# Relative-position attention of a one-core Trainium2 kernel: one packed query in place of two, keys packed by ScalarE's DMA queue, value products of four heads together

### What is the reference?

```python
q = (xn @ Wq.T + bq).reshape(b, t, h, dh)
k = (xn @ Wk.T + bk).reshape(b, t, h, dh)
v = (xn @ Wv.T + bv).reshape(b, t, h, dh)
p = (pos_emb @ Wpos.T).reshape(2 * t - 1, h, dh)
content_score = jnp.einsum('bthd,bshd->bhts', q + u_bias, k)
pos_score = jnp.einsum('bthd,phd->bhtp', q + v_bias, p)
pos_score = _rel_shift(pos_score)
score = (content_score + pos_score) / math.sqrt(dh)
attn = jax.nn.softmax(score, axis=-1)
ctx = jnp.einsum('bhts,bshd->bthd', attn, v).reshape(b, t, d)
return ctx @ Wout.T + bout
```

### What was edited?

- One packed query instead of two. The query with u_bias (QQ) serves both products. The rotated query needs q + v_bias, so three contraction rows of ones are added under the query (75 rows instead of 72), and under the position weights three rows with the bf16 parts of (v_bias - u_bias) times these weights, made once before the first layer (`attn3_weights_dve`, `attn3_weights_pe`, `split_weights`).
- ScalarE issues the key operand's store (behind head 6) and load (behind head 8) on its own DMA queue, and waits for the store ahead of the load. SyncE keeps the query's store and loads.
- `pv_pe` runs for every fourth unit and makes four heads in four groups of 32 columns; the transposed exponentials get 8 buffers instead of 4.

```diff
-            a3_qkp = half_scratch("a3_qkp", [P, NQ, 3, H3, T])
+            a3_pos = sb("a3_pos", [KA3, 2, H3, D], BF16)
+            a3_qkp = half_scratch("a3_qkp", [P, NQ, 2, H3, T])
-            a3_pT = scratch("a3_pT", [P, 4, TQ, T])
+            a3_pT = scratch("a3_pT", [P, 8, TQ, T])
-            NPK = 16 * (2 * SPLITS + 1)
+            NPK = 16 * (SPLITS + 1)
...
             def attn3_weights_dve(dve):
-                for i in range(2):
-                    nc.vector.tensor_tensor(b3[:, i:i + 1], bcol3[:, 0:1], bcol3[:, 2 + i:3 + i], ALU.add)
-                nc.vector.tensor_scalar(b3[:, 2:3], bcol3[:, 1:2], SC3, None, ALU.mult).then_inc(a3_w, 1)
+                nc.vector.tensor_tensor(b3[:, 0:1], bcol3[:, 0:1], bcol3[:, 2:3], ALU.add)
+                nc.vector.tensor_scalar(b3[:, 1:2], bcol3[:, 1:2], SC3, None, ALU.mult).then_inc(a3_w, 1)
+                nc.vector.tensor_scalar(a3_shift[:], table[:, C_HEAD:C_HEAD + H3], bcol3[:, 3:4], None, ALU.mult)\
+                    .then_inc(a3_shifted, 1)
+                dve.wait_ge(a3_shifted, 1)
+                nc.vector.scalar_tensor_tensor(a3_shift[:], table[:, C_HEAD:C_HEAD + H3], bcol3[:, 2:3], a3_shift[:],
+                                               ALU.mult, ALU.subtract).then_inc(a3_shifted, 1)
+                dve.wait_ge(a3_turned_shift, 1)
+                nc.vector.tensor_scalar(shift_row[:], bank[0:H3, 4, 0:D], -1.0, None, ALU.mult)\
+                    .then_inc(a3_shifted, 1)
+
+            def attn3_weights_pe(pe):
+                pe.wait_ge(a3_shifted, 2)
+                nc.tensor.matmul(bank[0:H3, 4, 0:D], a3_shift[:], w3["pos"][:], start=True, stop=True)\
+                    .then_inc(a3_turned_shift, 1)
+                pe.wait_ge(a3_shifted, 3)
...
             def attn3_pos_pool(pool):
                 pool.wait_ge(consts_loaded, 16 * len(loads))
+                split_weights(w3["pos"][:], pos_rest[:], pos_split, a3_pos_made, pool)
+                pool.wait_ge(a3_shifted, 3)
+                split_weights(shift_row[:], shift_rest[:], shift_split, a3_shift_made, pool)
...
             def first_act(b, ks):
...
-                    nc.scalar.wait_ge(a3_kept.sem, (s * NQ + b) * 48 + 48)
                     for k in ks:
+                        a3_kept[k].wait_free(nc.scalar, s, 16 * (b + 1))
                         nc.scalar.activation(a3_split[:, k, 0, :], cols(k), ACT.Identity, bias=b3[:, k:k + 1])\
                             .then_inc(a3_x1.sem, 1)
...
             def pack_sync(b):
...
-                    for k in (QV, QU, KK):
-                        a3_x3.wait(nc.sync, s, 3 * b + ORDER.index(k) + 1)
-                        nc.sync.dma_start(packed_dram[b, k].rearrange("i p t -> p i t"), a3_split[:, k, :, :])\
-                            .then_inc(a3_kept.sem, 16)
-                        a3_kept.wait(nc.sync, s, 48 * b + 16 * (ORDER.index(k) + 1))
-                        packed = a3_qkp[:, b, k, :, :].rearrange("r h t -> r (h t)")
-                        if k == KK:
-                            nc.sync.dma_start(packed[0:KP3], by_split(packed_dram[b, k], T)).then_inc(a3_packed[b], 16)
-                        else:
-                            for i in range(SPLITS):
-                                at = i * SPLITS * DH3
-                                nc.sync.dma_start(packed[at:at + SPLITS * DH3], by_other(packed_dram[b, k, i], T))\
-                                    .then_inc(a3_packed[b], 16)
+                    a3_x3.wait(nc.sync, s, 2 * b + QQ + 1)
+                    nc.sync.dma_start(packed_dram[b, QQ].rearrange("i p t -> p i t"), a3_split[:, QQ, :, :])\
+                        .then_inc(a3_kept[QQ].sem, 16)
+                    a3_kept[QQ].wait(nc.sync, s, 16 * (b + 1))
+                    packed = a3_qkp[:, b, QQ, :, :].rearrange("r h t -> r (h t)")
+                    for i in range(SPLITS):
+                        at = i * SPLITS * DH3
+                        nc.sync.dma_start(packed[at:at + SPLITS * DH3], by_other(packed_dram[b, QQ, i], T))\
+                            .then_inc(a3_packed[b], 16)
+                return fn
+
+            def keys_out_act(b):
+                def fn(g, u):
+                    s = g + rep * G
+                    a3_s.wait(nc.scalar, s - 1, H3 * (b + 1))
+                    a3_x3.wait(nc.scalar, s, 2 * b + KK + 1)
+                    apart(nc.scalar)
+                    nc.scalar.dma_start(packed_dram[b, KK].rearrange("i p t -> p i t"), a3_split[:, KK, :, :])\
+                        .then_inc(a3_kept[KK].sem, 16)
+                return fn
+
+            def keys_in_act(b):
+                def fn(g, u):
+                    s = g + rep * G
+                    a3_kept[KK].wait(nc.scalar, s, 16 * (b + 1))
+                    apart(nc.scalar)
+                    packed = a3_qkp[:, b, KK, :, :].rearrange("r h t -> r (h t)")
+                    nc.scalar.dma_start(packed[0:KP3], by_split(packed_dram[b, KK], T)).then_inc(a3_packed[b], 16)
                 return fn
...
-                    q = a3_qkp[0:KP3, b, QV, h, :]
+                    q = a3_qkp[0:KA3, b, QQ, h, :]
...
-                        last = nc.tensor.matmul(dst, a3_qkp[0:KP3, b, QU, h, i * P:(i + 1) * P],
+                        last = nc.tensor.matmul(dst, a3_qkp[0:KP3, b, QQ, h, i * P:(i + 1) * P],
                                                 a3_qkp[0:KP3, b, KK, h, :], start=False, stop=True)
...
-                    a3_pv.wait(nc.scalar, s, w - 3)
-                    nc.scalar.activation(a3_pT[:, w % 4, :, :].rearrange("p j t -> p (j t)"), bank[:, 2, :], ACT.Copy)\
+                    a3_pv.wait(nc.scalar, s, w - 7)
+                    nc.scalar.activation(a3_pT[:, w % 8, :, :].rearrange("p j t -> p (j t)"), bank[:, 2, :], ACT.Copy)\
                         .then_inc(a3_copied.sem, 1)
...
-                    a3_copied.wait(nc.tensor, s, w + 2)
+                    a3_copied.wait(nc.tensor, s, w + 4)
                     if h == 0:
                         a3_vc.wait(nc.tensor, s, b + 1)
-                    if h % 4 == 0:
-                        a3_ctx.wait_free(nc.tensor, s, w // 4 + 1)
+                    a3_ctx.wait_free(nc.tensor, s, w // 4 + 1)
                     for j in range(TQ):
-                        for k in range(2):
-                            at = (h + k) % 4 * ST
+                        for k in range(4):
+                            at = k * ST
                             one = nc.tensor.matmul(bank[at:at + ST, 3, 0:T], a3_v[:, b, j, h + k, :],
-                                                   a3_pT[:, (w + k) % 4, j, :], start=(j == 0), stop=(j == TQ - 1))
+                                                   a3_pT[:, (w + k) % 8, j, :], start=(j == 0), stop=(j == TQ - 1))
...
-                if w % 2 == 0:
-                    of(pe, pv_pe, w - 4)
+                if w % 4 == 2:
+                    of(pe, pv_pe, w - 6)
...
                 if v == 1:
-                    act.append((ahead[0], first_act(ahead[1], (QV, QU))))
-                if v == 2:
-                    act.append((ahead[0], first_act(ahead[1], (KK,))))
+                    act.append((ahead[0], first_act(ahead[1], (QQ, KK))))
                 if v == 4:
                     act.append((ahead[0], values_act(ahead[1])))
+                if v == 6:
+                    act.append((ahead[0], keys_out_act(ahead[1])))
+                if v == 8:
+                    act.append((ahead[0], keys_in_act(ahead[1])))
```

More of the change, by code:

```diff
@@ L37 @@
 C_TINY = C_NEGHALF + 32
-C_ALL = C_TINY + 1
-ARENA = 27648
+C_HEAD = C_TINY + 1
+C_ALL = C_HEAD + 16
+ARENA = 25728
 def host_table():
@@ L69, in host_table @@
     t[:, C_TINY] = 1e-6
+    t[:, C_HEAD:C_ALL] = s % 16 == np.arange(16)[None, :]
     return t
@@ L338, in macaron @@
         programs = {"tensor": [], "vector": [], "scalar": [], "gpsimd": [], "sync": []}
-        packed_dram = nc.dram_tensor("packed_dram", (NQ, 3, 3, P, T), BF16, kind="Internal").ap()
+        shift_dram = nc.dram_tensor("shift_dram", (2, 3, 16, D), BF16, kind="Internal").ap()
+        packed_dram = nc.dram_tensor("packed_dram", (NQ, 2, 3, P, T), BF16, kind="Internal").ap()
         pos_dram = nc.dram_tensor("pos_dram", (2, 3, P, D), BF16, kind="Internal").ap()
@@ L1847, in macaron @@
         KP3 = SPLITS * SPLITS * DH3
+        KA3 = KP3 + SPLITS
         if "attn3" in used:
@@ L1869, in macaron @@
             SC3 = DH3 ** -0.5
-            b3 = sb("b3", [P, 3])
+            b3 = sb("b3", [P, 2])
+            a3_shift = sb("a3_shift", [P, H3])
+            shift_row = sb("shift_row", [H3, D])
+            shift_rest = sb("shift_rest", [H3, D])
+            shift_split = sb("shift_split", [H3, 2, SPLITS, D], BF16)
             wqT3, wkT3, wvT3, woT3 = (sb(f"w3{k}T", [P, P]) for k in ("q", "k", "v", "out"))
@@ L1876, in macaron @@
             pos_rest = sb("pos_rest", [P, D])
-            a3_pos = sb("a3_pos", [KP3, 2, H3, D], BF16)
```

(82 more changed lines are left out.)

### What does the profiler show before the change?

The page is one execution under the profiler, slowest core; times in us unless marked ns, Lnnn a source line. Parts: engine busy times, 40 slices in busy tenths (PEclk is TensorE's granted clock), DMA queues, the critical chain, the costliest instruction groups (busy, mean ns, idle before and its releaser), DMA issues.

```text
span 6109.9 us, 74475 instructions
## 1 busy us (share of the span) xinstructions
PE 4812.9 (79%) x19786; PEld 2830.8 (46%) x19786; DVE 3789.8 (62%) x11610; ACT 2987.0 (49%) x5250; POOL 1120.0 (18%) x1540
## 2 busy tenths in 40 slices
PE   4788888858888888888888888888588447788864
PEld 2677777743333333333333333333255335555543
DVE  4455544567777767667767767767656744444466
ACT  1100000017888778787877878778122124444421
POOL 1000000022222222222222222222200012222210
PEclk9888888879999999999999999999799768899976
DMA  1000000000000000000000000000000001111100
GB/s 45 1 1 1 1 1 1 1 18 1 1 18 1 14 4 6 13 1 18 0 14 4 0 18 0 14 4 0 0 0 0 0 26 43 42 47 48 45 3 14
DMA packets 103971, 71.55 MB, mean 12 GB/s; under 512 B 59092, under 2 KB 97705, under 8 KB 100025
## 3 DMA queue, kind: packets, MB, share of 16 engines
q1 hardware_dynamic: 103608, 67.64, 3.8%
HBM read 55.89 MB, written 11.73 MB: 11 GB/s over the span
## 4 chain that ended last, share of the span: by engine, by line
PE 44%; DVE 24%; issue 13%; ACT 8%; DMA 6%; POOL 2%; SPq 1%; DVEq 1%; ACTq 0%; POOLq 0%
PE bank L1489 7%; DMA packed_dram<-arena 4%; PE bank L1522 4%; PE bank L1503 4%; PE bank L1211 3%; DVE arena L1653 3%; PE bank L1516 3%; DVE arena L1639 3%; PE bank L1208 3%; DVE arena L1622 2%; DMA arena<-packed_dram 2%; PE bank L1200 2%; DVE arena L1278 2%; DVE arena L1664 2%; DVE arena L1630 1%
## 5 line engine op out<-in xcount | busy, mean ns | idle before, releaser
L1489 PE MATMUL bank<-arena 128*128 (+1 forms) x3072 | 1471.8, 616 | 13.7 <-ACT arena L1551 12.1
L1489 PEld LDWEIGHTS bank<-arena 128*128 128x128 f32 x3072 | 598.1, 199 | 742.4 <-issue 709.5
L1622 DVE SCALAR_TENSOR_TENSOR arena<-arena 128x256 f32<-128x256 f32 x1024 | 391.9, 421 | 776.6 <-ACT arena L1551 772.4
L1503 PE MATMUL bank<-arena 128*128 128x512 f32 x1024 | 564.6, 634 | 219.8 <-DVE arena L1653 218.6
L1564 ACT ACTIVATE arena<-arena,const_table 128x256 f32<-128x256 f32 x1024 | 558.5, 600 | 79.0 <-POOL arena L1691 78.9
L1691 POOL TENSOR_SCALAR arena<-arena 128x512 f32<-128x512 f32 x512 | 316.7, 618 | 1354.5 <-DVE arena L1633 1347.1
L1639 DVE SCALAR_TENSOR_TENSOR arena<-bank,bv,arena 128x256 f32<-128x256 f32 x1024 | 450.4, 478 | 0.0
L1653 DVE SCALAR_TENSOR_TENSOR arena<-arena 128x256 f32<-128x256 f32 x1024 | 448.8, 480 | 0.7 <-issue 0.7
L1550 ACT ACTIVATE arena<-bank,bqk 128x512 f32<-128x512 f32 x512 | 350.0, 684 | 160.3 <-PE bank L1489 133.8
L1503 PEld LDWEIGHTS bank<-arena 128*128 128x128 f32 x1024 | 167.9, 191 | 556.6 <-DVE arena L1653 503.0
L1633 DVE SCALAR_TENSOR_TENSOR arena<-bank,bqk,arena 128x512 f32<-128x512 f32 x512 | 384.4, 751 | 18.1
(11 more groups left out here) (338 smaller groups left out, 8845.0 us busy)
## 6 DMA issues: line engine op xcount, KB each, us to landing
arena<-packed_dram SPq DMA_DIRECT2D x96, 192.0 KB
packed_dram<-arena SPq DMA_DIRECT2D x48, 192.0 KB, 8.4
arena<-packed_dram SPq DMA_DIRECT2D x16, 576.0 KB
arena<-in_L_attn_Wk_dram SPq DMA_DIRECT2D x16, 256.0 KB, 3.1
arena<-in_L_attn_Wq_dram SPq DMA_DIRECT2D x16, 256.0 KB, 3.8
arena<-in_L_attn_Wv_dram SPq DMA_DIRECT2D x16, 256.0 KB, 4.1
arena<-in_L_attn_Wo_dram SPq DMA_DIRECT2D x8, 512.0 KB, 3.8
arena<-in_L_attn_W_dram SPq DMA_DIRECT2D x16, 256.0 KB, 3.0
```

What stands on the lines that cost most here:

```text
L1489: nc.tensor.matmul(bank[:, RING1[m % 5], :], w1p[k][:, i * P:(i + 1) * P], zT_of(g), start=True, stop=True).then_inc(a1_proj.sem, 1)
L1503: nc.tensor.matmul(bank[:, 6, :], wo1[:, i, :], a1_att[:, i % 4, :], start=(i == 0), stop=(i == NB1 - 1)).then_inc(a1_outd.sem, 1)
L1622: last = nc.vector.scalar_tensor_tensor(seqs(a1_kf[:, i % 2, :])[q], seqs(a1_ek[:, i % 2, :])[q], 1.0, seqs(a1_kf[:, i % 2, :])[q], ALU.mi ...
```

### How long did it take before?

| what | value |
|---|---|
| time, median of 3 | 6107.69 us (6101.62 to 6109.22) |
| profiled execution, its time | 6111.76 us |
| its span, granted TensorE clock | 6109.9 us, 0.889 |
| busy share: PE, DVE, ACT, POOL | 79%, 62%, 49%, 18% |
| chain that ended last: PE, DVE, issue, ACT, DMA | 44%, 24%, 13%, 8%, 6% |
| the stage's first and last rotated query (`rot_pe`, L2084) | 5003.4 and 5849.2 us |
| one sequence of it, 5432.8 to 5487.5 us: PE busy, granted clock | 44.80 of 54.70 us, 0.91 |
| granted clock at 5425 to 5430, 5430 to 5435, 5435 to 5440, 5440 to 5445 us | 0.74, 0.50, 0.73, 1.00 |

### What did the forecast say?

The changed stage was taken as bound by TensorE and, once per sequence, by the packing chain. 180 + 17 + 25 + 10 - 16 - 6 = 210 us less gave 5898 us, range 5845 to 5960.

### What happened to the run time?

Run time went down by 2.8%.

The changed kernel took 5930.02 us (median of 4, 5917.33 to 5940.81) against 6104.65 us (6098.53 to 6109.22) for the kernel before: 174.6 us less, ratio 0.9718 with a 95% interval of 0.9700 to 0.9735. The profiled execution took 5937.09 us, its span is 5935.3 us.

What follows compares the result with a forecast made beforehand.

Steps and rivals of the forecast that it cites:

- Stalls and their clock loss: At each sequence's end in the changed stage, TensorE's 9.5 us waits (143 us) and 1.2 GHz spells after them (37) go: 180 us.
- Why the stalls would go: In packing: two operands on two queues land about 20 us after the first store, not 34, ahead of the 16th head.
- ScalarE's wait for its key store: Ahead of the key load, ScalarE's wait costs some 1 us of TensorE's time per sequence, 16 us lost.
- Value products: Value products with four column groups side by side: 0.4 us less per four heads, over 64 fours 25 us gained.
- Start of the stage: At the changed stage's start, where the first sequence waits 35.65 us, about 17 us gained.
- longer preparation of weights: Preparing the weights takes longer, about 6 us lost.
- one activation, residual and cast fewer per sequence: In each sequence of the changed stage, one fewer of each of these operations, about 10 us gained in all.
- The way to the other side: Key store lands after 8.5 us, holding ScalarE 8 us per sequence (+128); four-wide products serialise (+70): about 6130 us; slower 0.03.

### Why was the prediction right in its sum, and where its steps missed?

The forecast was 210 us less, to 5898 us, range 5845 to 5960; measured were 174.6 us less, 5930.02 us.

The main cause of the outcome is the packing chain: one of its three operands is gone, and with it the wait of TensorE at the end of each sequence. With that part of the change alone, keys still packed by SyncE and value products still in pairs, the kernel took 5929.75 us, no more than the whole change. TensorE's idle time in the stage fell from 151.7 to 7.7 us and its granted clock rose from 0.90 to 0.99. The other two parts together brought nothing on top of it. The stage, from its first to its last rotated query, took 845.8 us before, and with one packed query (one profiled execution each):

| | value products of two heads | of four heads |
|---|---|---|
| keys packed by SyncE | 665.7 us | 644.1 us |
| keys packed by ScalarE | 681.5 us | 673.5 us |

Products of four heads gain 21.6 us with SyncE's queue and 8.0 us with ScalarE's. The second queue, as the change uses it, costs 15.8 us with pairs and 29.4 us with fours.

Point by point:

- **Stalls and their clock loss, 180 us forecast: right.** With one packed query alone the stage was 180.1 us shorter, 144.0 us of idle time and 36.1 us of PE busy time; forecast were 143 and 37. The path was read from one wait, of 9.7 us in 15 sequences, that ended last and from the clock at 1.2 GHz behind it.
- **Why the stalls would go: partly wrong.** The forecast had both operands back about 20 us after the first store, and compared that with the old chain's 34 us. What it must be compared with is the work that lies over it. TensorE had run out of work about 24 us after the first store in the kernel before, and after 21.0 us with products of four heads. The chain of two operands on SyncE's queue is 23.8 us. So with pairs it is just covered (0.7 us of wait in 15 sequences), and with fours it is not: TensorE then waited about 2 us again in each of 15 sequences, 29.0 us in all (5903.97 us). In the changed kernel the key load was issued 12.8 us after the first store in the sequence read; the key load of the kernel before took 10.2 us from issue to the query that waited for it, so an estimated 23 us there too.
- **ScalarE's wait for its key store, 16 us forecast: far too small.** The forecast took 1 us a sequence, from no row, although the kernel before showed what a store behind loads costs: the second operand's store was issued at 5403.41 us, behind the first operand's loads, and the loads that wait for it 8.5 us later:

```profile
5411.93 2.14 SPq L2059 DMA_DIRECT2D arena<-packed_dram  x3
```

  The forecast kept this figure for its worst case only. In the changed kernel the key store, on ScalarE's queue, landed in 8.7 us, as the query loads were moving, where the query store took 2.1 us. ScalarE stood 4.13 us, TensorE 2.72 us in the sequence read, and the clock fell, so that the value products behind it took 1.94 us instead of 1.07. With both stores issued ahead of all loads, and by SyncE, TensorE's idle time in the stage fell from 46.7 to 10.8 us and its busy time from 626.8 to 593.8 us: 69 us of stage, and 5862.72 us in all. That is the price of the changed kernel's order of transfers. Moving only ScalarE's wait and the key load two heads later gave back 29 of the 69 us (stage 644.4 us); the rest came only with the key store ahead of the query loads. The Trainium skill, page "DMA: Bandwidth & Descriptors", section "Queues, rings and completion order", says that a transfer's semaphore write lands only after every earlier write of the same DMA engine, across its queues; the 8.7 us against 2.1 us agree with it, though no run here tells that ordering apart from plain sharing of the engines.
- **Value products, 25 us forecast: too small in worth, too large in effect.** Sixteen records of four heads took 1.07 us where eight of two heads took 1.06, so a whole block is saved per four heads. Where the chain was hidden, PE was busy 64.2 us less for it. In the changed kernel putting the pairs back cost 5 us only (5935.38 against 5930.02 us, within the scatter): faster heads reach the point where ScalarE waits sooner, so that TensorE idles 46.7 instead of 19.3 us at a clock of 0.94 instead of 0.99. The Trainium skill, page "TensorEngine Tiling (Array Packing)", section "Theoretical Speedup", gives up to four times for a dimension of 32 or less; the trace agrees for the step from two groups of 32 columns to four, which did twice the work in the same time (1.07 against 1.06 us).
- **Start of the stage, 17 us forecast: nearly right.** Its first rotated query waited 21.83 us instead of 35.65, 13.8 us less. The forecast's own figures for the chain, 20 us instead of 34, would have given 14. Here the key store was issued ahead of the query loads, and the chain took 19.9 us, as forecast for every sequence.
- **Small terms.** The longer preparation of weights was put at 6 us; the first layer norm began at 85.4 instead of 83.0 us, 2.4 us later. The 10 us for one activation, residual and cast fewer per sequence do not show: with one packed query alone ScalarE was busy 8.6 us less in the stage, VectorE 4.9 and GpSimd 14.9, but the 180.1 us that the stage lost are TensorE's idle time and clock, and leave nothing for them.
- **The way to the other side: its mechanism was there, not its size.** The stall did move to ScalarE's wait for the key store, but TensorE lost 1.8 to 3.3 us of idle time by it in a sequence, not 8, and the four-wide products did not serialise. Nor does its sum come out: 128 us lost in place of 16 and 70 lost in place of 25 gained leave 3 us of gain, about 6105 us and not 6130.

The stage adds up from runs: 180.1 us less by one packed query, 61.1 less by products of four heads where the chain is hidden (665.7 to 604.6 us), 68.9 more by the changed kernel's order of transfers, that is 172.3 us less. The 61.1 us are read from two kernels that differ in the order of the stores too. Forecast for the stage were 180 + 25 + 10 - 16 = 199. The 53 us too little for ScalarE's wait and the 36 too little for the products were opposite in sign and partly hid each other, which was luck; the 10 us that do not show are the rest. With 13.8 us less at the stage's start and 2.4 more for the preparation, 184 us are explained; 175 came. The other 9 us lie outside the stage: its first store came at 4982.94 us instead of 4970.03, and of these 12.9 us the preparation explains only 2.4. Layers that the change leaves alone made up the rest, and why was not settled. In the five other kernels with one packed query the first store came between 4972.13 and 4981.15 us, so part of it is scatter from run to run; both kernels with three operands come earlier, at 4969.04 and 4970.03 us, so a part may belong to the change.

What the second queue alone is worth was also measured: in the kernel before, with three operands, it took the chain from 33.65 to 31.3 us, the 15 waits at a sequence's start from 145.1 to 105.5 us and the time to 6061.06 us, 50 us less. With two operands and products of four heads it costs: with keys on SyncE's queue the kernel took 5903.97 us, with ScalarE's 5930.02 us. With the key load moved two heads later on ScalarE's queue it took 5901.46 us, and its stage 644.4 us against 644.1 with SyncE, so it is the hold of ScalarE, not the queue, that costs there.

### What carries over to other kernels?

When a chain of transfers is hidden under compute, compare its new length with the work that lies over it, not with its old length, and count that the same change may make that work shorter. A wait for a transfer does not belong in the order of an engine that the busiest engine needs, unless the transfer has surely landed; here a second queue did not make it land sooner while other loads were moving, but issuing the small stores ahead of the large loads did. When a saving on the busiest engine brings nothing, look for the fixed wait in the same period that has grown by as much.

### What did the runs show of the hardware?

- Equal stores of 192 KB landed in 2.1 or in 8.7 us, and what was moving decided it, not the queue. The changed kernel shows both on ScalarE's queue. At the stage's start the key store was issued 0.97 us ahead of the query loads; in the 15 later sequences it was issued behind them (windows 4980 to 5004 and 5018 to 5660 us):

```profile
packed_dram<-arena ACTq DMA_DIRECT2D x1, 192.0 KB, 2.1
packed_dram<-arena ACTq DMA_DIRECT2D x15, 192.0 KB, 8.7
```

  With both stores on SyncE's queue and ahead of the loads, the median of all 32 was 2.1 us.
- Short idle times cost about as much again through the clock. In the changed kernel PE idles of 1.8 to 3.3 us, in 15 of the 16 sequences, took the stage's granted clock from 0.99 to 0.94; 35.9 us of idle time more than with the stores first came with 33.0 us of busy time more. The length of the idle time did not decide whether the clock fell: behind 13 of the 15 the value products took 1.40 to 1.94 us instead of 1.07, behind the other two (2.81 and 2.07 us idle) they took 1.07. Three of the 15, each with the four transposes behind the idle time and the value products behind them:

```profile
5032.74 0.63 PE L2196 MATMUL bank<-const_table,arena 128*128 128x128 f32 x4 [2.81 <-ACT arena L2207]
5033.30 1.07 PE L2223 MATMUL bank<-arena 128*32 128x256 f32 x16
```
```profile
5118.49 0.65 PE L2196 MATMUL bank<-const_table,arena 128*128 128x128 f32 x4 [1.78 <-ACT arena L2207]
5119.07 1.40 PE L2223 MATMUL bank<-arena 128*32 128x256 f32 x16
```
```profile
5201.64 1.12 PE L2196 MATMUL bank<-const_table,arena 128*128 128x128 f32 x4 [1.80 <-ACT arena L2207]
5202.68 1.94 PE L2223 MATMUL bank<-arena 128*32 128x256 f32 x16
```

  In the first the granted clock stayed at 1.00 (2.4 GHz) from 5032.74 to 5040 us. In the second it was 1.00 during the transposes and 0.50 (1.2 GHz) from 5120 to 5122.5 us, so it fell when TensorE was already busy again. In the third it was 0.50 as soon as TensorE went on.
